# A ring of twelve two-tile slots, with half of the loads and stores as 2 MB in rows of 16 KB

## The edit

The ring becomes 12 slots of two tiles each (the same bytes). Tiles 0 to 3 of every image are loaded in pairs, 2 MB in rows of 16 KB, tiles 4 to 7 one by one. For stores it is the other way: tiles 0 to 3 one by one, tiles 4 to 7 in pairs, except in the last image, where all are single. A paired load waits for a paired store of its slot, a single one for a single store, so semaphores are kept per slot and part. A paired store is issued once both its tiles are made. For the last image, the scratch for ScalarE's copies lies in slots that the image before it has stored in pairs.

```diff
@@ -26,13 +26,23 @@
     PAIR = 2 * CHUNK
     HALVES = TILE // PAIR
-    UNITS = TILES * KB
-    SLOTS = 24
+    WIDE = 2 * TILE
+    UNITS = TILES // 2 * KB
+    SLOTS = 12
     LAG = 2
     LAST = TILES - 1
     LAST_IMAGE = IMAGES - 1
     assert KB == 2 and HALVES == 2
+    def single_load(image, n):
+        return n >= TILES // 2
+    def single_store(image, n):
+        return n < TILES // 2 or image == LAST_IMAGE
@@ -60,19 +70,40 @@
     def tiles(image, n):
         return image * TILES + n
+    def expands(image, n, k):
+        return tiles(image, n) * KB + k
+    def expand_of(e):
+        return e // (TILES * KB), e % (TILES * KB) // KB, e % KB
     def units(image, n, k):
-        return tiles(image, n) * KB + k
+        return tiles(image, n) // 2 * KB + k
     def slot(image, n, k):
         return units(image, n, k) % SLOTS
-    def marks(image, n, k):
-        return 16 * (units(image, n, k) // SLOTS + 1)
     def unit(u):
-        return u // UNITS, u % UNITS // KB, u % KB
+        return u // UNITS, u % UNITS // KB * 2, u % KB
+    WHOLE = 2
+    def counted(single):
+        marks, table = {}, {}
+        for u in range(IMAGES * UNITS):
+            image, n, k = unit(u)
+            for i in range(2):
+                part = i if single(image, n) else WHOLE
+                key = part, u % SLOTS
+                if part != WHOLE or i == 0:
+                    marks[key] = marks.get(key, 0) + 16
+                table[image, n + i, k] = *key, marks[key]
+        return table
+    LOADED, STORED = counted(single_load), counted(single_store)
     SOFTMAX_SCALE = 1.0 / (M * float(IC) ** 0.5)
@@ -88,7 +119,7 @@
             return ctx.enter_context(nc.semaphore(name))
-        ring = sb("ring", [P, SLOTS, TILE])
+        ring = sb("ring", [P, SLOTS, WIDE])
         y_sb = sb("y_sb", [P, 2, CHUNK])
         t_sb = sb("t_sb", [P, CHUNK])
         GROUPS = CHUNK // P
@@ -125,9 +156,14 @@
         ps_col = ps_s[0:IC, 196:197]
         ps_v = ps_s[:, 256:256 + C]
-        x_loaded = [sem(f"x_loaded{s}") for s in range(SLOTS)]
-        stored = [sem(f"stored{s}") for s in range(SLOTS)]
-        last_stored = [sem(f"last_stored{u}") for u in range(UNITS)]
+        x_loaded = {key: sem(f"x_loaded{key[0]}_{key[1]}") for key in sorted({(p, s) for p, s, _ in LOADED.values()})}
+        ALL_STORED = {}
+        for (image, _, _), (part, s, marks) in STORED.items():
+            if image < LAST_IMAGE:
+                ALL_STORED[part, s] = marks
+        stored = {key: sem(f"stored{key[0]}_{key[1]}") for key in sorted(ALL_STORED)}
+        last_stored = [sem(f"last_stored{u}") for u in range(TILES * KB)]
         weights_loaded = sem("weights_loaded")
         zeroed = sem("zeroed")
         ident_ready = sem("ident_ready")
@@ -153,59 +189,88 @@
         DVE_STEPS = 4
+        def tile_of(image, n, k):
+            return ring[:, slot(image, n, k), bass.ts(n % 2, TILE)]
+        def wide_of(image, n, k):
+            return ring[:, slot(image, n, k)]
         def spare(n):
-            return (IMAGES * UNITS + n) % SLOTS
+            return LAST_IMAGE - 1, TILES // 2 + n // 4 * 2 + n % 2, n // 2 % 2
         def shift_of(image, n, k):
-            return ring[:, spare(n), bass.ts(k, PAIR)] if image == LAST_IMAGE else shift[:]
+            return tile_of(*spare(n))[:, bass.ts(k, PAIR)] if image == LAST_IMAGE else shift[:]
         def block_of(image, n, k, half):
-            return ring[:, slot(image, n, k), bass.ts(half, PAIR)]
+            return tile_of(image, n, k)[:, bass.ts(half, PAIR)]
         block = ctx.enter_context(nc.Block())
         @block.sync
         def _(sp):
-            def load(u):
-                image, n, k = unit(u)
-                s = slot(image, n, k)
-                sp.dma_start(ring[:, s], x_blocks[image, :, k, bass.ts(n, TILE)]).then_inc(x_loaded[s], 16)
+            def load(image, n, k):
+                part, s, _ = LOADED[image, n, k]
+                if part == WHOLE:
+                    sp.dma_start(wide_of(image, n, k), x_blocks[image, :, k, bass.ts(n // 2, WIDE)])\
+                        .then_inc(x_loaded[part, s], 16)
+                else:
+                    sp.dma_start(tile_of(image, n, k), x_blocks[image, :, k, bass.ts(n, TILE)])\
+                        .then_inc(x_loaded[part, s], 16)
+            def freed(image, n, k):
+                part, s, marks = STORED[image, n, k]
+                sp.wait_ge(stored[part, s], marks)
             def store_last(n, k):
                 sp.wait_ge(out_added, MADE[LAST_IMAGE, n, k, 0])
                 sp.wait_ge(out_added if by_vector(LAST_IMAGE, n, k, 1) else shift_added, MADE[LAST_IMAGE, n, k, 1])
-                sp.dma_start(out_blocks[LAST_IMAGE, :, k, bass.ts(n, TILE)], ring[:, slot(LAST_IMAGE, n, k)])\
+                sp.dma_start(out_blocks[LAST_IMAGE, :, k, bass.ts(n, TILE)], tile_of(LAST_IMAGE, n, k))\
                     .then_inc(last_stored[n * KB + k], 16)
-            for u in range(SLOTS):
-                load(u)
-            for u in range(IMAGES * UNITS - SLOTS):
-                image, n, k = unit(u)
-                sp.wait_ge(stored[slot(image, n, k)], marks(image, n, k))
-                load(u + SLOTS)
+            for image in range(IMAGES):
+                for n in range(0, TILES, 2):
+                    for i, k in [(i, k) for i in range(2 if single_load(image, n) else 1) for k in range(KB)]:
+                        if units(image, n, k) >= SLOTS:
+                            old_image, old_n, old_k = unit(units(image, n, k) - SLOTS)
+                            freed(old_image, old_n + i, old_k)
+                        load(image, n + i, k)
             for n in range(TILES):
                 for k in range(KB):
                     store_last(n, k)
-            for s in range(SLOTS):
-                sp.wait_ge(stored[s], 16 * ((LAST_IMAGE * UNITS - 1 - s) // SLOTS + 1))
-            for u in range(UNITS):
+            for key in stored:
+                sp.wait_ge(stored[key], ALL_STORED[key])
+            for u in range(TILES * KB):
                 sp.wait_ge(last_stored[u], 16)
         @block.gpsimd
         def _(pool):
             def add_shift(image, n, k):
-                made = MADE[image, n, k, 1]
                 x_of = block_of(image, n, k, 1)
-                pool.wait_ge(wy_copied, made)
+                pool.wait_ge(wy_copied, MADE[image, n, k, 1])
                 pool.tensor_tensor(x_of, x_of, shift_of(image, n, k), ALU.add).then_inc(shift_added, 1)
+            def made(image, n, k):
+                for half in range(HALVES):
+                    pool.wait_ge(out_added if by_vector(image, n, k, half) else shift_added, MADE[image, n, k, half])
             def store(image, n, k):
-                s = slot(image, n, k)
-                pool.wait_ge(out_added, MADE[image, n, k, 0])
-                pool.wait_ge(out_added if by_vector(image, n, k, 1) else shift_added, MADE[image, n, k, 1])
-                pool.dma_start(out_blocks[image, :, k, bass.ts(n, TILE)], ring[:, s]).then_inc(stored[s], 16)
+                part, s, _ = STORED[image, n, k]
+                if part == WHOLE:
+                    if n % 2 == 1:
+                        made(image, n - 1, k)
+                        made(image, n, k)
+                        pool.dma_start(out_blocks[image, :, k, bass.ts(n // 2, WIDE)], wide_of(image, n, k))\
+                            .then_inc(stored[part, s], 16)
+                else:
+                    made(image, n, k)
+                    pool.dma_start(out_blocks[image, :, k, bass.ts(n, TILE)], tile_of(image, n, k))\
+                        .then_inc(stored[part, s], 16)
             pool.memset(ident[:], 0.0).then_inc(zeroed, 1)
             pool.wait_ge(zeroed, 1)
@@ -224,14 +289,15 @@
         @block.tensor
         def _(pe):
             def chunk(image, n, k, q):
-                return ring[:, slot(image, n, k), bass.ts(q, CHUNK)]
+                return tile_of(image, n, k)[:, bass.ts(q, CHUNK)]
             def theta(image, n):
                 if tiles(image, n) > 0:
                     pe.wait_ge(t_copied, tiles(image, n))
                 for k in range(KB):
-                    pe.wait_ge(x_loaded[slot(image, n, k)], marks(image, n, k))
+                    part, s, marks = LOADED[image, n, k]
+                    pe.wait_ge(x_loaded[part, s], marks)
                     for q in range(QUADS):
                         mm = pe.matmul(ps_t[q * IC:(q + 1) * IC, :], theta_sb[:, k, :], chunk(image, n, k, q),
                                        start=(k == 0), stop=(k == KB - 1))
@@ -263,8 +329,8 @@
                         pe.wait_ge(v_ready, image + 1)
                 for half in range(HALVES):
-                    if units(image, n, k) > 0:
-                        before = *unit(units(image, n, k) - 1), half
+                    if expands(image, n, k) > 0:
+                        before = *expand_of(expands(image, n, k) - 1), half
```

(7 more changed lines are left out.)

## The program it belongs to

```python
xf = x.reshape(b, c, m)                       # b=16, c=256, m=16384
g_x = jnp.einsum('ic,bcm->bim', g_w, xf) + g_b[None, :, None]
t = jnp.einsum('ic,bcm->bim', theta_w, xf) + theta_b[None, :, None]
mu = jnp.mean(t, axis=-1)
sigma = jnp.einsum('bim,bjm->bij', t, t) / m - mu[:, :, None] * mu[:, None, :]
attn = jax.nn.softmax(sigma / math.sqrt(ic), axis=-1)
y = jnp.einsum('bij,bjm->bim', attn, g_x)
w_y = jnp.einsum('ci,bim->bcm', w_w, y) + w_b[None, :, None]
return (w_y + xf).reshape(b, c, h, w)
```

## Where the time went without the edit

| | before |
|---|---|
| median of 3 runs | 1290.64 us (1290.63 to 1292.05) |
| profiled execution | 1289.75 us, span 1288.0 us |
| busy share of the span | PE 81%, DVE 45%, ACT 26%, POOL 35% |
| DMA | 538.14 MB, mean 418 GB/s |
| chain of waits | DMA 49%, PE 35%, DVE 7%, ACT 3%, POOL 3% |

### Profiler output for the unedited kernel

One profiled execution on the slowest core, in us unless ns is written; L12 is line 12 of the kernel. 1 busy time (PEld: TensorE's weight loads), 2 busy tenths in 40 slices (PEclk: granted clock), 3 DMA queues, 4 the chain that ended last, 5 costly groups with the idle time before them and its releaser, 6 DMA issues.

```text
span 1288.0 us, 17448 instructions
## 1 busy us (share of the span) xinstructions
PE 1048.5 (81%) x7392; PEld 358.4 (28%) x7392; DVE 575.9 (45%) x605; ACT 332.1 (26%) x456; POOL 450.2 (35%) x381
## 2 busy tenths in 40 slices
PE   5898978879688796877969779698796977969775
PEld 1332323323222232222323223222232222322221
DVE  1363635526264362543626436254362643626434
ACT  1232322213122231222313223122131322313233
POOL 0152533415244151442514415144151442514337
PEclk9999999979999898999989989889898988989988
DMA  9999999999999999999999999999999999999969
GB/s 392 421 417 425 426 426 427 426 427 425 426 426 426 426 426 426 426 426 416 423 426 424 427 403 426 426 409 426 416 422 425 421 425 416 415 426 420 425 283 392
DMA packets 73997, 538.14 MB, mean 418 GB/s; under 512 B 8224, under 2 KB 8384, under 8 KB 8384
## 3 DMA queue, kind: packets, MB, share of 16 engines
q1 hardware_dynamic: 39168, 285.23, 53.1%
q0 software_dynamic: 34560, 251.67, 46.5%
q10 hardware_dynamic: 192, 0.13, 0.0%
HBM read 268.57 MB, written 268.44 MB: 417 GB/s over the span
## 4 chain that ended last, share of the span: by engine, by line
DMA 49%; PE 35%; DVE 7%; ACT 3%; POOL 3%; issue 2%; SPq 1%; DVEq 0%; POOLq 0%
DMA out_dram<-ring 34%; DMA ring<-in_x_dram 15%; PE ps_out L272 14%; PE ps_y L253 11%; PE ps_t L236 5%; DVE ring L416 5%; PE ps_s L243 4%; POOL ring L202 3%; ACT shift L352 1%; PE ps_s L285 1%; SPq L172 1%; DVE tT L408 1%; ACT t_sb L335 1%; PE ps_s L279 1%; ACT t_sb L364 1%
## 5 line engine op out<-in xcount | busy, mean ns | idle before, releaser
L416 DVE SCALAR_TENSOR_TENSOR ring<-ps_out,weights_sb,ring 128x1024 f32<-128x1024 f32 x378 | 471.0, 1273 | 198.4 <-PE ps_out L272 197.2
L272 PE MATMUL ps_out<-y_sb,v_sb 32*128 32x512 f32 x2048 | 360.3, 649 | 49.1 <-DVE ring L416 38.5
L236 PE MATMUL ps_t<-ring,weights_sb 128*32 128x512 f32 x2048 | 270.4, 634 | 119.1 <-DMA ring<-in_x_dram 111.3
L208 POOL DMA_DIRECT2D out_dram<-ring x240 | 132.9, 554 | 628.8 <-DVE ring L416 566.4
L202 POOL TENSOR_TENSOR ring<-ring,shift 128x1024 f32<-128x1024 f32 x120 | 282.7, 2355 | 167.6 <-ACT shift L352 167.6
L408 DVE STREAM_TRANSPOSE tT<-t_sb 128x512 f32<-128x512 f32 x128 | 91.2, 713 | 456.6 <-ACT t_sb L335 430.3
L253 PE MATMUL ps_y<-ring,weights_sb 128*32 128x512 f32 x2048 | 284.1, 668 | 0.0
L352 ACT ACTIVATE shift<-ps_out,weights_sb 128x1024 f32<-128x1024 f32 x120 | 133.8, 1115 | 527.9 <-PE ps_out L272 527.9
L243 PE MATMUL ps_s<-tT 128*128 128x129 f32 x1024 | 155.1, 296 | 41.8 <-DVE tT L408 41.6
L272 PEld LDWEIGHTS ps_out<-y_sb,v_sb 32*128 32x128 f32 x2048 | 107.3, 186 | 248.7 <-issue 104.7
L243 PEld LDWEIGHTS ps_s<-tT 128*128 128x128 f32 x1024 | 130.3, 199 | 164.1 <-DVE tT L408 107.3
(11 more groups left out here) (25 smaller groups left out, 51.0 us busy)
## 6 DMA issues: line engine op xcount, KB each, us to landing
ring<-in_x_dram SPq DMA_DIRECT2D x256, 1024.0 KB, 11.3
out_dram<-ring POOLq DMA_DIRECT2D x240, 1024.0 KB, 32.3
out_dram<-ring SPq DMA_DIRECT2D x16, 1024.0 KB, 5.1
weights_sb<-in_weights_dram ACTq DMA_DIRECT2D x1, 98.0 KB, 5.2
w_sb<-in_w_wT_dram ACTq DMA_DIRECT2D x1, 32.0 KB, 5.7
```

Of the source, the lines that this page charges most:

```text
L208: pool.dma_start(out_blocks[image, :, k, bass.ts(n, TILE)], ring[:, s]).then_inc(stored[s], 16)
L236: mm = pe.matmul(ps_t[q * IC:(q + 1) * IC, :], theta_sb[:, k, :], chunk(image, n, k, q), start=(k == 0), stop=(k == KB - 1))
L272: mm = pe.matmul(ps_out[:, half, c, :], v_sb[rows, bass.ts(k, P)], y_sb[rows, n % 2, :], start=True, stop=True)
L416: dve.scalar_tensor_tensor(out=x_of, in0=ps_out[:, half, :, :], scalar=w_bias[:, k:k + 1], in1=x_of, op0=ALU.add, op1=ALU.add).then_inc(ou ...
```

## Timing with the edit

The changed kernel took 1300.9 us as a median of 6 runs (1298.1 to 1302.7), the kernel before 1290.9 us (6 runs). The forecast was 1287 us, 1280 to 1296.

The account below looks back on a forecast made before the run. The prediction took the DMA transfers as the bound, so only packet costs could be won: 1290.6 us - 5.6 for fewer packets + 2 for the end = 1287 us, range 1280 to 1296 in 8 of 10 cases.

Parts of the forecast that it names:

- The kernel is bound by its transfers, PE follows: Whole kernel before: queues fill 99.6% of the DMA engines' span, 426 GB/s when steady; PE, 81% busy, waits on loads.
- Fewer packets, 17856 less, worth about 5.6 us: Both big queues: joined transfers drop 15872 data and 1984 completion packets, at about 5 ns each over 16 engines.
- Stores of 16 KB against loads of 8 KB leave these a third, 11.1 us become about 15: Last loads at the end: if engines alternate by packets, a third of the rate, not half; up to 4 us lost.
- Inside the loop the coarser hand-over is hidden by the backlog of 32 us of stores: Image loop: later hand-over should cost nothing, since a store waits 32 us before it lands.
- The end pays 2 us: Last image, no backlog: slowed last loads could cost up to 4 us; 2 us charged.
- The sum, -5.6 + 2: Whole kernel: 1290.6 us less 5.6 for packets plus 2 for the end gives 1287 us.
- the strongest way to slower: Every image: free packets, last loads slowed 4 us, queues dry part of a microsecond: about 1297 us; slower overall 0.27.

## Looking back

### Why the prediction was wrong

The main cause: an image's last load lands about 18 us after the store that frees its slot instead of 11, and in the last image, with nothing behind to hide it, this goes into the time. Read from the two traces, of the 9.2 us between the spans 6.6 are this one load (17.7 us instead of 11.1) and 1.9 the stretch from its landing to the end (60.1 instead of 58.2 us). Only 0.8 us was lost ahead of it: the store that frees the load landed at 1219.4 instead of 1218.6 us. No run delayed the last image's load alone, so this split rests on the traces.

What makes the load late is in two parts. A hand-over by two tiles lets several loads free at once: with the old 8 KB packets, pairs on both sides cost 0.41% and the last load took 18.0 us. And store packets of 16 KB take two thirds of the bytes while loads of 8 KB run beside them: 200 and 201 packets, 2.82 and 1.43 MB in 10 us. Large store packets decide the outcome. With the paired stores cut back to two transfers in 8 KB packets, and pairs and 16 KB loads kept, the last load took 10.6 us and the kernel was at 0.9981 of the time before (0.9964 to 0.9998); the changed kernel, which differs from it in nothing else, at 1.0062.

Point by point:

- **The kernel is bound by its transfers, PE follows.** Right as an average: the full stretches run at 426 GB/s before and about 429 after. It left out that one chain per image, store, load, compute, has to close within the same 80 us.
- **Fewer packets, 17856 less, worth about 5.6 us.** The count was right (73728 to 55872), and the size plausible, but the gain did not show: the last freeing store came 0.8 us later, not earlier. The usual 8 KB packet is recorded at 309 ns, the usual 16 KB one at 611 and a completion at 9, so 15872 x 7 ns + 1984 x 9 ns over 16 engines is 8 us at most; the sum of the two queues' shares fell by only 2.5 us (99.6% of 1288.0 us to 98.7% of 1297.2 us). Against it stand 4 us more of idle transfers in the loop (14 instead of 10 us from 110 to 1200 us, at 427 GB/s). Between the runs with paired 8 KB stores, making the loads 16 KB was worth 0.60% (1.0041 to 0.9981), but that holds the faster last load as well.
- **Stores of 16 KB against loads of 8 KB leave these a third, 11.1 us become about 15.** Right in kind; the packet counts show it. The size held only in the first images, 15.6 to 16.9 us, and was short in the later ones, up to 21.3, because the load queue was also fuller: in one image, up to and with the last load, it moved 3.41 MB in 20 us, in the kernel before 2.36 MB in 11 us. That pairs alone make this load late (18 to 20 us with 8 KB packets) was not seen.
- **Inside the loop the coarser hand-over is hidden by the backlog of 32 us of stores.** Right for the schedule, and not for the idle time. When the load grows by 9 us the store's wait shrinks by 8 (32.5 to 24.9 us), and the freeing stores land within 2 us of the old times in all images. But the backlog is used up by it: in the 13.5 us behind the last load of one image the stores moved 0.23 MB where it had been 2.83, and the engines fell to 319 GB/s where the kernel before fell to 379. There is a limit, too. With the old kernel's order of loads changed, so that the last load landed 13.5 us later than before, the freeing stores fell behind by up to 14 us and the time rose by 0.71% (1.0044 to 1.0098 as a ratio).
- **The end pays 2 us.** This is the step that failed. Of a load that was to grow by 4 us, half was charged. It grew by 6.6 us there, nothing of it came back, and from its landing to the end it took 1.9 us more: 8.5 us. The 1.9 us are not the late load's doing: with the paired stores cut back to 8 KB packets, where the load took 10.6 us, that stretch was 60.0 us as well.
- **The sum, -5.6 + 2.** Measured it is +0.8 up to the last freeing store and +8.5 behind it. "Every image's last loads are slowed" was named as the strongest way to slower, with 1297 us and queues dry for part of a microsecond per image. That is what the traces show (4 us in 14 images), but the measured 1300.9 lies beyond it, as the load at the end was slowed by more than 4 us.

Still open: how many of the 7 us each of queue length and 2:1 sharing has in the changed kernel itself. The two are not additive: 16 KB stores added 0.46% to 8 KB loads and 0.81% to 16 KB loads. Open as well is why the last load takes longer from image to image, and where the 1.9 us come from.

### What to carry to other kernels

When two queues share full DMA engines, count packets, not transfers: the queue with the larger packets gets the larger share, so give the larger packets to the side that the critical chain waits on, here the loads, and keep the other side's small. A long wait in a saturated queue is slack only as long as it lasts: the schedule of the stores took up a delay of 7 us per image here, and not one of 13.5 us. Before calling a delay hidden, look at the next pause in the supply of work and ask whether anything is still queued then, and charge the last round of a loop with the whole delay. Coarser hand-over in a ring can make the last load wait even with unchanged packets (18.0 us instead of 11.2).

### What was not expected of the hardware

One of the 16 engines falls behind the others. In the kernel before, from 1236 to 1240 us, no load is left and the last stores trickle:

```profile
GB/s 0 82 0 0 0 82 0 0 82 0 0 82 0 0 82 0 0 82 0 0 82 0 0 82 0 0 0 82 0 0 82 0 0 82 0 0 82 0 0 82
...
q0 software_dynamic: 15, 0.11, 6.4%
```

A share of 6.4% is one engine of sixteen, one packet after the other. A transfer has landed only when all its 16 completions are there. In the trace of the kernel before the last completion came, in the median of all transfers, 0.3 us after the last but one at 100 to 200 us of the trace, and 8.1 us after it at 1100 to 1200 us; in the changed kernel 0.3 and 2.5 us. So the landing times above are those of the slowest engine. The Trainium skill, page "DMA: Bandwidth & Descriptors", section "Latency and other measured facts", names two engines that are usually slower in traces; that one lags agrees, which one it is these records don't tell, and why the lag differs between the kernels was not tested.
